# Other places for h's block maxima, inverses and first scales, for two gates in the head, and for the loads of the first stacks, in a fused attention and FP4 feed-forward kernel

### What is the reference?

```python
def fp4_quant_dequant(x):            # blocks of 16 along the last dim
    xb = x.reshape(x.shape[:-1] + (x.shape[-1] // 16, 16))
    scale = jnp.maximum(jnp.max(jnp.abs(xb), axis=-1, keepdims=True) / 6.0, 1e-12)
    xn = xb / scale
    idx = jnp.searchsorted(_MID, jnp.abs(xn))        # grid 0, .5, 1, 1.5, 2, 3, 4, 6
    return (_GRID[idx] * jnp.sign(xn) * scale).reshape(x.shape)

def fp4_linear(x, w):
    return jnp.einsum('bsk,nk->bsn', fp4_quant_dequant(x), fp4_quant_dequant(w))

x = L0_attn_x                                        # (4, 1024, 128) float32
xn = _layernorm(x)
# attention: 16 heads of 8, T = 1024
qkv = (xn @ W_qkv.T + b_qkv).reshape(4, 1024, 16, 24)
q, k, v = qkv[..., :8], qkv[..., 8:16], qkv[..., 16:]
att = softmax(einsum('bthd,bshd->bhts', q, k) / sqrt(8))
attn = einsum('bhts,bshd->bthd', att, v).reshape(4, 1024, 128) @ W_out.T + b_out
# feed-forward, 352 wide
h = silu(fp4_linear(xn, w_gate)) * fp4_linear(xn, w_up)
return x + attn + fp4_linear(h, w_down)
```

### Which lines change?

In the groups `h_maxima(G + 2)` moves from behind maximum 12 of the second half to behind `turn_maxima(G, 1)`, and `h_inverses(G + 2)` from behind maximum 12 of the next half to behind its maximum 7. At the start of the groups `h_maxima(1)` and `h_inverses(1)` move behind the first `turn_maxima`, and GpSimd does `scales_h(0)` ahead of the third parts of the last chunk and `scales_h(1)` behind `max_parts(0, 0)`. In the head the gates of tiles 0 and 1 come later in VectorE's order: tile 0 behind `offset_x`, tile 1 between the addition (`lift_x`, new as a function) and the subtraction (`round_x`). SyncE loads the first stacks half by half, ahead of the stores of the third parts of chunks 3 and 4, where it loaded all twelve pieces between the stores of chunks 1 and 2. No operation is added, removed or resized.

```diff
--- before.py
+++ after.py
@@ -329,18 +329,24 @@
                     sp.dma_start(kst[row:row + MROWS, par, :, :, :],
                                  minus_ones[:, :].unsqueeze(1).to_broadcast([MROWS, 4, 512])).then_inc(ones_in, 16)
 
-            def store_parts(b, half):
+            def store_parts(b, half, loads=()):
 
                 c = b * 2 + half
                 for part, ready in enumerate((part1, part2, part3)):
+                    if part == 2:
+                        for p in loads:
+
+                            for h in range(2):
+                                sp.wait_ge(parts_out[h], 2 * PARTS * 16)
+                            load_stacks(0, 0, (p,))
                     for qk in range(2):
                         sp.wait_ge(ready, c * 2 + qk + 1)
                         dst = stacks_dram[qk, b * (2 * GB):(b + 1) * (2 * GB), HS * part:HS * (part + 1), :, half, :]
                         sp.dma_start(dst, qk_p[:, half, qk, part, :]).then_inc(parts_out[half], 16)
 
-            def load_stacks(G, par):
-
-                for p in range(2):
+            def load_stacks(G, par, ps=range(2)):
+
+                for p in ps:
                     for first, n, qpart, kpart in RUNS:
                         row, rows = 64 * p + first * HS, n * HS
                         src = stacks_dram[0, G * 2 + p, qpart * HS:(qpart + 1) * HS, :, :, :].rearrange("r i h t -> r (i h t)")
@@ -425,14 +431,8 @@
                 if not last:
                     max_rows(G + 1, 0, 1 - par)
 
-            for half in range(2):
-                store_parts(0, half)
-            for half in range(2):
-                sp.wait_ge(parts_out[half], 2 * PARTS * 16)
-            load_stacks(0, 0)
-            for b in range(1, B):
-                for half in range(2):
-                    store_parts(b, half)
+            for c in range(CHUNKS):
+                store_parts(c // 2, c % 2, {3: (0,), 4: (1,)}.get(c, ()))
             for half in range(2):
                 sp.wait_ge(parts_out[half], B * (2 * PARTS * 16))
             max_rows(0, 0, 0)
@@ -594,19 +594,20 @@
 
 
             scale_down()
-            for c in range(CHUNKS):
+            for c in range(CHUNKS - 1):
                 third_parts(pool, c)
                 if c == 1:
                     round_down()
             scales_h(0)
+            third_parts(pool, CHUNKS - 1)
             split_h(0)
-            scales_h(1)
             pool.wait_ge(vg_zero, 1)
             pool.wait_ge(v_ready, CHUNKS)
             group_values(0, 0)
             round_h(0)
             restore_h(0)
             max_parts(0, 0)
+            scales_h(1)
             split_h(1)
             round_h(1)
             for G in range(GROUPS):
@@ -715,12 +716,14 @@
                 dve.wait_ge(quant_step, WSTEPS + c * XSTEPS + 6)
                 round_offset(xb).then_inc(quant_step, 1)
 
+            def lift_x(c):
+
+                dve.wait_ge(quant_step, WSTEPS + c * XSTEPS + 7)
+                nc.vector.tensor_tensor(xa, xa, xb, ALU.add).then_inc(quant_step, 1)
+
             def round_x(c):
 
-                at = WSTEPS + c * XSTEPS
-                dve.wait_ge(quant_step, at + 7)
-                nc.vector.tensor_tensor(xa, xa, xb, ALU.add).then_inc(quant_step, 1)
-                dve.wait_ge(quant_step, at + 8)
+                dve.wait_ge(quant_step, WSTEPS + c * XSTEPS + 8)
                 nc.vector.tensor_tensor(xa, xa, xb, ALU.subtract).then_inc(quant_step, 1)
 
             def restore_x(c):
@@ -766,14 +769,15 @@
                 scaled_x(c + 1)
                 if c == 0:
                     inverse_deviations(later, 1)
-                if c >= 0:
-                    gate(c, 0)
                 binades_x(c + 1)
                 if c == 1:
                     down_offset()
+                offset_x(c + 1)
+                if c >= 0:
+                    gate(c, 0)
+                lift_x(c + 1)
                 if c >= 0:
                     gate(c, 1)
-                offset_x(c + 1)
                 round_x(c + 1)
                 if c >= 0:
                     remainders(c + 1)
@@ -808,18 +812,18 @@
                 nc.vector.reciprocal(rden[:, par, :], den[:, par, :]).then_inc(rden_ready, 1)
 
             def group(G, par, first, last):
-                maxima(G, 1, 2 * (LEAD - BT), 13)
+
+                maxima(G, 1, 2 * (LEAD - BT), 16)
+                turn_maxima(G, 1)
                 if G + 2 < GROUPS:
                     h_maxima(G + 2)
-                maxima(G, 1, 13, 16)
-                turn_maxima(G, 1)
                 if last:
                     reciprocals(G - 1, 1 - par)
                 if not last:
-                    maxima(G + 1, 0, 0, 13)
+                    maxima(G + 1, 0, 0, 8)
                     if G + 2 < GROUPS:
                         h_inverses(G + 2)
-                    maxima(G + 1, 0, 13, 16)
+                    maxima(G + 1, 0, 8, 16)
                     if not first:
                         reciprocals(G - 1, 1 - par)
                     turn_maxima(G + 1, 0)
@@ -834,15 +838,15 @@
             for k in range(CT):
                 gate(CHUNKS - 1, k)
                 maxima(0, 0, 2 + k, 3 + k)
-            h_maxima(1)
-            maxima(0, 0, 6, 11)
-            h_inverses(1)
-            maxima(0, 0, 11, 16)
+            maxima(0, 0, 6, 16)
             turn_maxima(0, 0)
 
             dve.wait_ge(bias_psum, 1)
             nc.vector.tensor_tensor(bout_b[:, :], obank[:, 0:P], bout_b[:, :], ALU.add).then_inc(bias_folded, 1)
-            maxima(0, 1, 0, 2 * (LEAD - BT))
+            h_maxima(1)
+            maxima(0, 1, 0, 2)
+            h_inverses(1)
+            maxima(0, 1, 2, 2 * (LEAD - BT))
             for G in range(GROUPS):
                 group(G, G % 2, G == 0, G == GROUPS - 1)
```

### What did one profiled run look like?

The page is one execution under the profiler, slowest core; times in us unless marked ns, Lnnn a source line. Parts: engine busy times, 40 slices in busy tenths (PEclk is TensorE's granted clock), DMA queues, the critical chain, the costliest instruction groups (busy, mean ns, idle before and its releaser), DMA issues.

```text
span 772.5 us, 17122 instructions
## 1 busy us (share of the span) xinstructions
PE 722.6 (94%) x6753; PEld 237.5 (31%) x6753; DVE 716.2 (93%) x813; ACT 640.8 (83%) x1224; POOL 355.4 (46%) x467
## 2 busy tenths in 40 slices
PE   2788988999999999999999999999999999999997
PEld 1555522323232222222222222222222222232343
DVE  6998999899999999999999999999999999999953
ACT  2677613798989898989898989898989898999983
POOL 3143378345454636363727272828181818191100
PEclk9899999899999999999999999999999999999998
DMA  6123211002020202020202220202022202020331
GB/s 157 37 88 114 83 50 38 8 7 67 6 69 4 71 4 72 5 70 5 70 4 69 60 70 5 71 4 70 5 70 58 71 4 70 5 70 5 84 98 55
DMA packets 43952, 38.09 MB, mean 49 GB/s; under 512 B 20224, under 2 KB 36240, under 8 KB 43872
## 3 DMA queue, kind: packets, MB, share of 16 engines
q1 hardware_dynamic: 43872, 37.00, 17.5%
HBM read 20.14 MB, written 16.79 MB: 48 GB/s over the span
## 4 chain that ended last, share of the span: by engine, by line
DVE 56%; PE 36%; issue 2%; ACT 2%; DMA 2%; SPq 1%; POOL 1%; DVEq 0%; ACTq 0%
DVE mx L796 46%; PE obank L1219 14%; PE mxbank L1137 14%; PE bank L1188 3%; PE bank L1172 1%; DVE amax_h L753 1%; PE mxbank L1254 1%; DMA stacks_dram<-qk_p 1%; PE bank L1197 1%; DVE late L738 1%; DVE h_all L746 1%; DVE stats L622 1%; POOL qk_p L286 1%; DVE amax_h L759 1%; DMA x_all<-in_x 1%
## 5 line engine op out<-in xcount | busy, mean ns | idle before, releaser
L796 DVE TENSOR_REDUCE mx<-mxbank 128x1 f32<-128x1024 f32 x512 | 586.2, 1210 | 20.1 <-PE mxbank L1137 18.3
L1000 ACT ACTIVATE probs<-bank 128x512 f32<-128x512 f32 x1013 | 547.6, 598 | 28.5 <-PE bank L1172 16.1
L1137 PE MATMUL mxbank<-kst,qst 48*128 48x512 bf16 x1024 | 309.3, 383 | 17.2 <-DVE mx L796 15.6
L1219 PE MATMUL obank<-probs,v_g 128*32 128x256 f32 (+1 forms) x4000 | 322.4, 397 | 0.0
L1172 PE MATMUL bank<-qst,kst 51*128 51x512 bf16 x1013 | 307.4, 383 | 1.3 <-ACT probs L1000 1.2
L1219 PEld LDWEIGHTS obank<-probs,v_g 128*32 128x32 f32 x4000 | 80.6, 108 | 203.5 <-issue 115.3
L568 POOL TENSOR_TENSOR mrow<-mxT,zero 128x32 bf16<-128x32 f32 x32 | 8.1, 252 | 289.1 <-DVE mxT L804 289.1
L1137 PEld LDWEIGHTS mxbank<-kst,qst 48*128 48x128 bf16 x1024 | 56.9, 94 | 220.8 <-DVE mx L796 172.6
L473 POOL TENSOR_SCALAR late<-late 128x704 f32<-128x704 f32 x96 | 72.6, 780 | 2.7
L1172 PEld LDWEIGHTS bank<-qst,kst 51*128 51x128 bf16 x1013 | 57.8, 94 | 17.7 <-ACT probs L1000 16.4
L286 POOL TENSOR_TENSOR qk_p<-late,qk_p 128x512 bf16<-128x512 f32 x16 | 24.9, 1575 | 57.2 <-DVE probs L270 54.4
(11 more groups left out here) (136 smaller groups left out, 515.7 us busy)
## 6 DMA issues: line engine op xcount, KB each, us to landing
stacks_dram<-qk_p SPq DMA_DIRECT2D x48, 128.0 KB
o_dram<-o_e SPq DMA_DIRECT2D x15, 256.0 KB, 2.7
o_dram<-o_e SPq DMA_DIRECT2D x15, 224.0 KB, 5.4
qst<-stacks_dram SPq DMA_DIRECT2D x32, 96.0 KB
kst<-stacks_dram SPq DMA_DIRECT2D x32, 96.0 KB
x_all<-in_x SPq DMA_DIRECT2D x4, 512.0 KB, 5.5
qst<-stacks_dram SPq DMA_DIRECT2D x32, 64.0 KB
kst<-stacks_dram SPq DMA_DIRECT2D x32, 64.0 KB
```

What stands on the lines that cost most here:

```text
L796: nc.vector.tensor_reduce(mx[:, half, col:col + 1], mxbank[n % 2][:, :], AX_X, ALU.max).then_inc(max_read, 1)
L1000: nc.scalar.activation(probs[:, slot(G, s), order(G, s)[j], :], ring(G, e)[:, :], ACT.Exp, scale=SCALE).then_inc(probs_ready, 1)
L1137: m = nc.tensor.matmul(mxbank[n % 2][:, s * 512:(s + 1) * 512], qst[64 * p:64 * p + KROWS, par, i, half, t * P:(t + 1) * P], kst[64 * p:64 ...
L1219: m = nc.tensor.matmul(obank[32 * k:32 * k + 32, cols], v_g[:, par, i:i + 2, :].rearrange("p a b -> p (a b)"), probs[:, slot(G, s), k, col ...
```

### How long did it take before?

| | us |
|---|---|
| median of 3 runs | 776.11 (775.19 to 776.57) |
| profiled execution, its own time | 774.25 |
| its span in the profile | 772.5 |

### What was expected?

The prediction took VectorE and TensorE to bind the groups in turn (38.03 and 38.17 of 39.20 us busy); groups 12.6, inverses 1.5 and stack loads 0.9 sum to 15.0 us saved, so 761.1 us, range 757.5 to 767.0.

### Did it help?

The kernel now needs 1.6% less time.

The changed kernel takes 763.41 us (median of 4 runs, 760.56 to 765.01) beside 776.00 us before: a ratio of 0.9835, 95% interval 0.9804 to 0.9865, or 12.6 us less. Its profiled execution took 763.43 us, with a span of 761.6 us.

What follows compares the result with a forecast made beforehand.

Steps and rivals of the forecast that it cites:

- The groups' term: In fourteen groups, block maxima and inverses of h fill VectorE's waits for TensorE: 0.9 us a group, 12.6 us in all.
- TensorE's own load: In each group, TensorE's 38.17 us busy leaves almost nothing, so 0.9 us was counted in place of 1.0.
- The inverses at the head's end: At the head's end, inverses no longer wait 1.90 us for GpSimd's scales, which come ahead of the last third parts: 1.5 us.
- The stack loads: In the head, VectorE's 0.90 us wait at 68 us, from stores held up behind the stack loads, goes: 0.9 us.
- The gates: In the head's chunks, waits of 0.38 us go, but GpSimd may now hold the addition too: nothing taken.

### Why was the prediction right?

**The main cause.** The kernel is 12.6 us faster (776.0 to 763.4 us) because two small VectorE operations in each of 14 of the 16 groups, the block maxima of h and the inverses of their scales, no longer hold TensorE up; they now run while VectorE waits for TensorE anyway. (The last two groups have no such operations.) With these two moves alone the kernel took 764.2 us beside 775.6, a ratio of 0.985, and a group 38.45 us in place of 39.22 us, exactly as with the whole change. That is 0.77 us a group and 10.8 us in 14. In the profiled executions before and after, the stretch from group 0's second transpose of row maxima to the last one is 9.8 us shorter (586.8 to 577.0 us), and it holds 13 of the 14.

**The groups' term was 12.6 us and measured 10.8 us.** The prediction took 0.9 us a group: 0.8 for the block maxima, which it let fit whole into VectorE's wait of 0.83 to 1.04 us behind TensorE's twelve feed-forward matmuls, 0.2 for the inverses, and 0.1 off for TensorE's own load. With the block maxima moved alone a group fell by 0.52 us, and with the inverses moved as well by 0.25 us more. The maxima do fit whole, but the wait that they fill has grown: from the transpose to the next maximum it is 182.42 - 181.11 = 1.31 us, where it was 1.05 us. VectorE gets there 0.8 us earlier and TensorE only 0.5 us earlier. The 0.3 us between them is put down to TensorE's own work, by the chain of waits alone, which ahead of the transpose runs through 16 of its matmuls with the exponentials, before and after alike; after the change it then stays on TensorE for 8.3 us (212.6 to 220.9 us in one group), with the block maxima off it. No run tested this. The inverses now fill the 0.19 us wait at TensorE's transposes of h in step 7; they gave 0.25 us, a little more than the 0.20 us that the prediction allowed them.

**The inverses at the head's end: 1.5 us predicted, 1.9 us freed.** VectorE's wait of 1.90 us for GpSimd's scales is gone altogether once these come ahead of the last third parts.

**The stack loads: 0.9 us predicted, 0.36 us freed.** VectorE's wait of 0.90 us at 68 us did come from stores held up behind twelve loads (ScalarE had waited 2.34 us for one of the stores at 64.6 us), and it went, also in the kernel with the loads moved and the gates at their old places. But the chunk behind it had been shorter for it (9.01 us), so that the two together took 19.63 us where two undisturbed ones take 19.27. (A chunk is one turn of the head's loop over four tiles.) A wait was read as a loss though the next chunk had given part of it back.

**The gates: nothing predicted, 1.9 us freed** (the 2.29 us that the chunks gained in all, less the 0.36 us of the loads). The gates are the multiplications of silu(gate) by up. This was the step that was wrong in direction, though small. The prediction had VectorE held by GpSimd's third parts in the addition as well as in the subtraction, and let this cancel the gates' waits of 0.38 and 0.33 us. The addition is held: it takes 1.44 us in place of 0.69. But the subtraction gets 0.3 us back, 1.21 us in place of 1.53, and the two gates run at their 0.51 us beside GpSimd unhurt. So a chunk loses 0.7 us of waits for 0.4 us of hold-up; it falls by some 0.4 us, from 9.63 to about 9.2 us, 0.1 us more than these two make, which is not taken apart; with the gates put back it took 9.63 us again. The Trainium skill, on the page "GPSIMD Engine Reference", section "1. Specifications", has GpSimd share its SBUF interfaces with VectorE, with contention for VectorE instructions that have two SBUF inputs. The trace agrees: the addition and the subtraction have two, the gates one, the other is in PSUM.

**What the prediction didn't name: the block maxima of tile pair 1 at the start of the groups.** Each group's feed-forward works on one pair of tiles; VectorE's operations on the second pair, tile pair 1, moved from ahead of VectorE's first transpose of row maxima to behind it, and GpSimd's first scale of them with them. VectorE reaches this transpose 4.8 us earlier, at 116.6 for 121.4 us. But 1.3 us of that is only the work that now stands behind it; with tile pair 1 put back the transpose came 3.5 us earlier, at 117.9 us. So the head gave 3.5 us where 2.4 were predicted: of the 4.2 us freed above some 0.7 us was lost again ahead of the transpose.
In the profiled execution 3.8 of the 4.8 us are gone by the end of group 0's maxima. The operations of tile pair 1 now stand right behind the transpose and one other small operation; together they leave TensorE waiting for 1.20 us in one piece, where the transpose and that operation alone had cost it 0.41 us. Within 2 us of the end of this wait TensorE's granted clock falls from 1.00 to 0.50, that is from 2.4 to 1.2 GHz, and stays there until about 138 us, through the last maxima ahead of group 0 and its first steps: some 17 us at the lower level where before it was some 7 us. Pairs of matmuls that took 0.60 us take 1.03 us there, and VectorE waits for them. With the operations of tile pair 1 put back and all else of the change kept, the clock held until 132 us, group 0 ended its maxima 3.3 us earlier, and the kernel took 760.1 us (759.8 to 760.5) for the whole change's 763.4 (760.6 to 765.0, in another session): 15.4 us less than the 775.6 us of the kernel before in the same session, close to the 15.0 us of the forecast. With this one move made in the kernel before, the kernel took 778.6 us beside 775.3, a ratio of 1.0047 with an interval of 1.0030 to 1.0065, and the clock fell at 122 us with the same wait of 1.20 us.
That the move costs time is shown, and that TensorE runs at the lower level for longer with it. That the wait in one piece is what brings the clock down is not shown. For it speaks that among the eight kernels profiled here the clock fell between this transpose and group 0 in all four that have this wait and in none of the four without. Against it speaks that a wait by itself need not do it: in the kernel before TensorE waited 1.43 us in one piece for VectorE, up to 102.85 us, and the clock stayed at 1.00 until 133 us. Its matmul behind that wait, and two windows around it (stretch, length, busy us of PE, PEld, DVE, ACT and POOL; the granted clock is the third number from the end):

```profile
102.85 0.39 PE L1137 MATMUL mxbank<-kst,qst 48*128 48x512 bf16 x1 [1.43 <-DVE mx L796]
```

```profile
99.00:102.00 3.00, 2.42 (x8) 0.79 (x6) 1.10 (x3) 0.93 (x2) 2.37 (x4) 1.00 0.50 153
102.00:105.00 3.00, 2.15 (x8) 0.90 (x8) 3.00 (x5) 0.13 (x1) 2.77 (x4) 1.00 0.22 73
```

Nor does the loss come in every execution: one of the four of the whole change had a mean granted clock of 0.988 and took 760.6 us, as with tile pair 1 put back, where the others had 0.978 to 0.981. No run changed the wait and nothing else. The Trainium skill, "TensorE: Matmul & The Clock Gate", section "What's actually happening", says that the throttled state is the default and that activity releases it; the traces agree in that the clock fell behind waits only, though not behind all of them.

So the forecast of 761.1 us came within 2.3 us by terms that were off both ways: of the 15.0 us the groups gave 1.8 us less, the head 1.1 us more, and the move of tile pair 1, which the sum left out, took back 3.3 us. That makes 11.0 us, and the spans of the two profiled executions differ by 10.9 us (772.5 to 761.6). The medians differ by 12.6 us because the profiled execution of the kernel before, at 774.25 us, was 1.75 us faster than its median. The mechanism and the size of the groups' gain were foreseen; that the sum came this close is in part luck.

### What carries over to other kernels?

Where two engines bind in turn, look for the wait of the one that has small side work, and put that work there: it is then free, but gains less than its length if the other engine has work of its own between the old place and the wait (0.52 us here of 0.8). Be wary of gathering small operations in one spot where TensorE hangs on the engine, just ahead of a dense stage: here the move made TensorE wait 1.2 us in one piece, a longer stretch at the lower clock came with it, and the kernel lost 3.3 us, while the same work in two places earlier on did no such harm. Look at the granted clock behind such a move. And count a wait as a loss only over the whole period of the loop, since the next turn may be the shorter for it.

### What did the runs show of the hardware?

TensorE's clock fell from 1.00 to 0.50 within 2 us of the end of a wait of 1.20 us though it had been busy for 3.00 of 3.00 us in the window ahead of it, and it didn't fall behind waits of 0.41 us. Yet it didn't fall behind waits of 1.76, 1.43 and 1.43 us in the head of the kernel before either (they ended at 37.7, 48.1 and 102.9 us), while it did behind one of 2.61 us that ended at 37.7 us in the kernel with the gates put back. So the length of a wait alone doesn't decide it. Once down it stayed down while TensorE was busy for the most part (2.57 to 3.00 us in each 3 us from 120 to 138 us). A wait of 1.20 us behind the first exponentials, some 2.4 us into group 0, was followed by a fall in the kernel before too, at 133 us, but it lasted for 7 us there, for some 10 us with only the groups' order changed, and for some 3.5 us with tile pair 1 put back. Why one lasts 17 us and another 3.5 us isn't settled.

Beside GpSimd's third parts VectorE's addition and subtraction of 128x512 elements, which read two operands from SBUF, took 1.44 and 1.21 us in place of 0.69 us each, while the gates, which read one operand from PSUM, kept their 0.51 us.
